# Small row transfers issued by SyncE, and the second channel mix two slots behind the first, in a four-layer spectral network on one core

**Profile.** The page is one execution under the profiler, slowest core; times in us unless marked ns, Lnnn a source line. Parts: engine busy times, 40 slices in busy tenths (PEclk is TensorE's granted clock), DMA queues, the critical chain, the costliest instruction groups (busy, mean ns, idle before and its releaser), DMA issues.

```text
span 2149.6 us, 71373 instructions
## 1 busy us (share of the span) xinstructions
PE 1921.8 (89%) x32224; PEld 1571.3 (73%) x32224; DVE 1153.8 (54%) x2480; ACT 1004.7 (47%) x1644; POOL 444.1 (21%) x423
## 2 busy tenths in 40 slices
PE   5998884798898999999999999998989888898895
PEld 4676662566676999999999999997767666666673
DVE  3676777896755433333333333332666565565663
ACT  4665554666563333333333333332655555555551
POOL 4111103975631000000000000002212111112100
PEclk9999996799998999999999999998999999999997
DMA  9334627415443111111111111115606616625222
GB/s 176 78 67 68 119 66 124 61 24 104 113 121 74 30 30 30 29 29 29 29 29 29 36 39 41 31 37 81 93 13 115 117 25 111 117 44 92 62 62 61
DMA packets 307391, 141.80 MB, mean 66 GB/s; under 512 B 283440, under 2 KB 305712, under 8 KB 307120
## 3 DMA queue, kind: packets, MB, share of 16 engines
q1 hardware_dynamic: 299440, 137.08, 33.8%
q10 hardware_dynamic: 7680, 0.60, 0.3%
HBM read 74.14 MB, written 62.91 MB: 64 GB/s over the span
## 4 chain that ended last, share of the span: by engine, by line
PE 79%; DVE 7%; issue 4%; ACT 3%; SPq 3%; ACTq 2%; DMA 0%; POOL 0%; DVEq 0%; POOLq 0%
PE ps L726 19%; PE ps L741 19%; PE ps L623 9%; PE ps L545 9%; PE ps L559 7%; PE ps L579 6%; PE ps L654 5%; PE ps L526 5%; ACTq L855 2%; DVE xs L1033 2%; SPq L377 1%; DVE xn L1070 1%; DVE xn L1068 1%; PE ps L711 1%; DVE u L1001 1%
## 5 line engine op out<-in xcount | busy, mean ns | idle before, releaser
L1168 DVE TENSOR_TENSOR gl<-g,gh 128x512 fp32r<-128x512 f32 x192 | 156.6, 816 | 477.5 <-ACT gh L930 477.5
L927 ACT ACTIVATE g<-ps,colp 128x512 f32<-128x512 f32 x192 | 132.5, 690 | 529.5 <-PE ps L726 529.5
L1001 DVE TENSOR_TENSOR u<-ps,clamp 64x192 f32<-64x192 f32 (+2 forms) x864 | 365.0, 422 | 24.6
L545 PEld LDWEIGHTS ps<-const,z 128*48 128x48 f32 x8384 | 275.2, 128 | 140.6 <-issue 132.0
L780 ACT ACTIVATE z<-ps 64x512 f32<-64x512 f32 x366 | 234.7, 641 | 154.7 <-PE ps L526 93.9
L545 PE MATMUL ps<-const,z 128*48 128x64 f32 (+1 forms) x8384 | 282.6, 222 | 15.5 <-issue 10.4
L823 ACT ACTIVATE h<-ps,w 113x512 f32<-113x512 f32 (+1 forms) x248 | 162.9, 657 | 255.3 <-PE ps L559 248.1
L1255 POOL COPY xn<-xs 128x512 f32<-128x512 f32 x144 | 151.8, 1090 | 565.3 <-PE ps L526 446.5
L741 PE MATMUL ps<-w2h,gh 128*128 128x384 f32 x768 | 262.0, 341 | 0.0
L741 PE MATMUL ps<-w2h,gl 128*128 128x384 f32 x768 | 258.4, 336 | 0.0
L559 PE MATMUL ps<-zf,w 112*64 112x512 f32 (+1 forms) x992 | 255.4, 587 | 3.3 <-ACT zf L800 1.7
(11 more groups left out here) (73 smaller groups left out, 2444.2 us busy)
## 6 DMA issues: line engine op xcount, KB each, us to landing
after<-xs SPq DMA_DIRECT2D x96, 384.0 KB, 6.3
xs<-after SPq DMA_DIRECT2D x94, 384.0 KB, 8.8
after<-om SPq DMA_DIRECT2D x32, 384.0 KB, 4.3
out<-xs SPq DMA_DIRECT2D x32, 384.0 KB, 6.1
xm<-after SPq DMA_DIRECT2D x30, 384.0 KB, 6.3
xs<-in_x SPq DMA_DIRECT2D x24, 384.0 KB, 8.3
wstage<-in_spectral SPq DMA_DIRECT2D x16, 210.0 KB, 5.8
xs<-in_x SPq DMA_DIRECT2D x4, 768.0 KB, 11.0
```

Of the source, the lines that this page charges most:

```text
L545: mm = pe.matmul(ps[a * SIDE:a * SIDE + BLOCK, F2_BANK, n * L.kh:(n + 1) * L.kh], z[:, g % 2, slot, :], basis(col + a * SIDE, L.kh), start ...
L1001: dve.tensor_tensor(modes(g, to, b, start, size), whole, limited, ALU.subtract).then_inc(u_ready, 1)
L1168: dve.tensor_tensor(gl[:, n % 4, :], g[:, n % 2, :], gh[:, n % 4, :], ALU.subtract).then_inc(g_low, 1)
```

**Starting point.**

| | before |
|---|---|
| median time of 3 runs | 2155.18 us (2154.57 to 2171.66) |
| time of the profiled execution | 2151.44 us |
| its span | 2149.6 us |
| TensorE busy (matmul) | 1921.8 us, 89% |
| VectorE busy | 1153.8 us, 54% |
| ScalarE busy | 1004.7 us, 47% |
| granted TensorE clock, mean | 0.956 |
| chain that ended last | PE 79%, DVE 7%, issue 4%, ACT 3%, SPq 3%, ACTq 2% |

**Reference program.**

```python
xf = rfft2(x)                       # 64 x 33 complex modes for each channel
o1 = relu(xf @ w1 + b1)             # complex product within each block of 48 channels
o2 = softshrink(o1 @ w2 + b2, 0.01)
x  = irfft2(o2) + x                 # 64 x 64 again, with the residual
```

**Modification.** The four small transfers of place_last are issued by SyncE, between the stores and loads of the units, and no longer by ScalarE. In the full layers m2 runs two slots behind m1's spectrum (lag 2) on TensorE and VectorE. The f1 pieces move to slots 3, 5 and 7, the f5 pieces to slots 3 to 8, one in each. The two bursts of group g - 2 stand in slots 1 and 2 of group g, where before the first of a group stood in slot 8 of the next group and the second in slot 1 of the one after. The row statistics of layer 0 move to slots 2 to 8. Layer 1 keeps its order.

```diff
@@ -67,16 +67,16 @@
         self.act, self.shrink, self.norm = act, shrink, norm
         self.full = kh == SIDE
         self.spread = 2 * BATCH if self.full else BATCH
-        self.first_burst = 1 if self.full else 0
 
         sizes = [6, 8, 8, 8, 8, 8, 8, 6, 6] if self.full else [16] * 4
         starts = [sum(sizes[:n]) for n in range(len(sizes))]
         self.groups = list(zip(starts, sizes))
         self.n = len(sizes)
 
-        self.f1_at = [2, 4, 6] if self.full else [1, 2, 3]
+        self.lag = 2 if self.full else 1
+        self.f1_at = [3, 5, 7] if self.full else [1, 2, 3]
         self.centre_at = [0, 1, 1, 2, 3, 3]
-        self.f5_at = [2, 3, 4, 5, 6, 6] if self.full else [1, 1, 2, 2, 3, 3]
+        self.f5_at = [3, 4, 5, 6, 7, 8] if self.full else [1, 1, 2, 2, 3, 3]
 
     def column(self, slot):
 
@@ -144,10 +144,17 @@
 
     if not layer_of(g).full:
         return [(g - 2, r) for r in range(BURSTS)] if t == 0 else []
-    return {1: [(g - 2, 1)], layer_of(g).n - 1: [(g - 1, 0)]}.get(t, [])
-
-
-STATS_AT = {0: (0, 1), 2: (2,), 3: (3,), 4: (4,), 5: (5,), 6: (6,), 7: (7,)}
+    return [(g - 2, t - 1)] if 1 <= t <= BURSTS else []
+
+
+def earlier(g, t, steps):
+
+    if t >= steps:
+        return [(g, t - steps)]
+    return [(g - 1, layer_of(g - 1).n + t - steps)] if g > segment_of(g)[0] else []
+
+
+STATS_AT = {2: (0,), 3: (1, 2), 4: (3,), 5: (4,), 6: (5,), 7: (6,), 8: (7,)}
 
 
 def leads(g):
@@ -401,6 +408,16 @@
                         sp.wait_ge(stored[buffer_of(unit)], LOADS * uses_before(unit) + 2 * 16 * BATCH)
                         load_tile(1, 1)
 
+            def place_last(g):
+
+                sp.wait_ge(v_ready, CHUNKS * (g + 1))
+                sp.wait_ge(last_kept, full_before(g + 1))
+                for b in range(BATCH):
+                    for j in range(2):
+                        row = SIDE + j * HALF
+                        sp.dma_start(v[row:row + 1, g % 2, b], turned_last[b * SIDE:(b + 1) * SIDE, g % 2, j * TWO:(j + 1) * TWO]
+                                     ).then_inc(v_whole, 16)
+
             def wait_stored(unit):
                 sp.wait_ge(stored[buffer_of(unit)], LOADS * (uses_before(unit) + 1))
 
@@ -426,9 +443,17 @@
                         sp.wait_ge(f2_done, groups_before(2 * BLOCKS))
                         sp.dma_start(w2raw[:, :].rearrange("p (k n) -> p k n", k=HC),
                                      w2.rearrange("(k p) n -> p k n", p=P)).then_inc(w2_loaded, 16)
+                    start, end = segment_of(2 * unit)
+                    full = layer_of(2 * unit).full
+                    if full:
+                        if 2 * unit == start:
+                            place_last(start)
+                        place_last(2 * unit + 1)
                     store_unit(unit)
                     if unit + 3 < UNITS and unit != 2 * PAIRS - 1:
                         load_weights(unit + 3)
+                    if full and 2 * unit + 2 < end:
+                        place_last(2 * unit + 2)
                     if unit == 2 * PAIRS - 3:
 
                         wait_stored(unit)
@@ -636,7 +661,7 @@
                         pe.wait_ge(v_whole, LAST_MOVES * full_before(g + 1))
                     if g + 1 == last:
                         pe.wait_ge(res_ready, PARTS * g)
-                    elif layer_of(g).full:
+                    else:
                         pe.wait_ge(z_ready, z_before(min(g + 3, last)))
                 elif g + 1 == last:
                     pe.wait_ge(res_ready, PARTS * g + 1)
@@ -664,40 +689,45 @@
                 for g in range(first, last):
                     L = layer_of(g)
                     for t in range(L.n):
-                        if t:
-                            m1(g, t - 1)
-                        elif g > first:
-                            m1(g - 1, layer_of(g - 1).n - 1)
                         bursts = [r for r in bursts_at(g, t) if r[0] >= first]
                         ahead = at_slot(L.f1_at, t) if g + 1 < last else []
                         behind = at_slot(L.f5_at, t) if g > first else []
-                        if not L.full:
+                        for n in earlier(g, t, 1):
+                            m1(*n)
+                        if L.full:
+                            f2(g, t)
+                            for r in bursts:
+                                f6(*r)
                             for k in ahead:
                                 f1(g + 1, k)
-                        f2(g, t)
-                        for r in bursts[0:1]:
-                            f6(*r)
-                        if L.full:
+                        else:
+                            for r in bursts[0:1]:
+                                f6(*r)
                             for k in ahead:
                                 f1(g + 1, k)
+                            f2(g, t)
                         for k in behind:
                             f5(g - 1, k)
-                        if t:
-                            m2(g, t - 1)
-                        elif g > first:
-                            m2(g - 1, layer_of(g - 1).n - 1)
-                        for r in bursts[1:]:
-                            f6(*r)
+                        for n in earlier(g, t, L.lag):
+                            m2(*n)
+                        if not L.full:
+                            for r in bursts[1:]:
+                                f6(*r)
                 g = last - 1
-                m1(g, layer_of(g).n - 1)
-                f6(g - 1, L.first_burst)
-                m2(g, layer_of(g).n - 1)
-                for r in range(L.first_burst + 1, BURSTS):
-                    f6(g - 1, r)
+                m1(g, L.n - 1)
+                if L.full:
+                    m2(g, L.n - 2)
+                    m2(g, L.n - 1)
+                    f6(g - 1, 0)
+                else:
+                    f6(g - 1, 0)
+                    m2(g, L.n - 1)
                 for k in range(CHUNKS):
+                    if k == 2:
+                        if L.full:
+                            f5_last(g)
+                        f6(g - 1, 1)
                     f5(g, k)
-                    if k == 1 and L.full:
-                        f5_last(g)
                 for r in range(BURSTS):
                     f6(g, r)
 
@@ -845,16 +875,6 @@
                                ps[:, inverse_bank(g, k), :].rearrange("p (c h) -> p h c", h=SIDE), ACT.Copy,
                                scale=layer_of(g).inverse).then_inc(v_ready, 1)
 
-            def place_last(g):
-
-                act.wait_ge(v_ready, CHUNKS * (g + 1))
-                act.wait_ge(last_kept, full_before(g + 1))
-                for b in range(BATCH):
-                    for j in range(2):
-                        row = SIDE + j * HALF
-                        act.dma_start(v[row:row + 1, g % 2, b], turned_last[b * SIDE:(b + 1) * SIDE, g % 2, j * TWO:(j + 1) * TWO]
-                                      ).then_inc(v_whole, 16)
-
             def split(m):
 
                 act.wait_ge(wpart_loaded, 16 * (m + 1))
@@ -873,14 +893,10 @@
                         ahead = at_slot(L.f1_at, t) if g + 1 < last else []
                         behind = at_slot(L.f5_at, t) if g > first else []
                         if L.full:
-                            if t == L.f5_at[-1] + 1 and g > first:
-                                place_last(g - 1)
                             for k in late:
                                 f1(g + 1, k, PIECES[2:3])
-                        if t:
-                            m1(g, t - 1)
-                        elif g > first:
-                            m1(g - 1, layer_of(g - 1).n - 1)
+                        for n in earlier(g, t, 1):
+                            m1(*n)
                         if not L.full:
                             for k in ahead:
                                 f1(g + 1, k, PIECES[0:2])
@@ -895,10 +911,9 @@
                                 f1(g + 1, k, PIECES[2:4])
                         for k in behind:
                             f5(g - 1, k)
-                        if L.norm and t:
-                            m2(g, t - 1)
-                        elif L.norm and g > first:
-                            m2(g - 1, L.n - 1)
+                        if L.norm:
+                            for n in earlier(g, t, L.lag):
+                                m2(*n)
                         if g == 1 and 1 <= t <= WPARTS:
                             split(t - 1)
                 g = last - 1
@@ -907,8 +922,6 @@
                     m2(g, layer_of(g).n - 1)
                 for k in range(CHUNKS):
                     f5(g, k)
-                if layer_of(g).full:
-                    place_last(g)
 
             def turn(r, i, k):
 
@@ -1113,10 +1124,13 @@
                 g = last - 1
                 if norm:
                     f6(g - 1, 0)
-                m2(g, layer_of(g).n - 1)
-                f6(g - 1, BURSTS - 1)
```

(7 more changed lines are left out.)

**After the run.** Run time went down by 2.7%.

The change makes the kernel faster: 2101.42 us (median of 4 runs, 2095.25 to 2106.04) against 2156.65 us of the kernel before, a ratio of 0.9728 with a 95% interval of 0.9673 to 0.9782. That is 55 us less, of which 45 us were forecast.

A forecast was written before the change was run, and what follows sets the result against it. TensorE was taken as the bound in the three full-spectrum layers, busy 89% of the span. Terms of -50 -10 -5 (clock) +15 +5 = -45 us gave a forecast of 2110 us, range 2080 to 2142.

The forecast's parts named there:

- The wait for h goes, 50 us: Full-spectrum layers: nearly all of the second mix's 49.5 us of waiting for h, in 28 occurrences, would go.
- Bursts wait 10 us less, and 15 us come back as the wait for the landing: +5 us: Full groups: some of 16.7 us of burst waits goes (-10); bursts waiting for the small transfers cost +15 us.
- the discount for half of the groups: Landing wait of about 1 us in 24 groups, 24 us, taken as 15: half might find SyncE and queue faster.
- A slow clock gives back 5 us: TensorE: a smoother stream of work wins back some slow clock, -5 us.
- At the end of layer 0, 5 us lost behind large loads: End of layer 0: SyncE may be busy with eight large loads when the last row is due, +5 us once.
- The strongest way to a slower kernel: SyncE issues small transfers late; every burst waits up to 7.0 us; about 2215 us; slower by over 1%: chance 0.07.
- the terms of waiting: The forecast's terms for TensorE's waits: -50, -10, +15 and +5 us.

**Why the prediction was right, and which of its terms were not.**

The main cause of the measured outcome is that ScalarE no longer issues the four small transfers of each full group. In the kernel before, these issues held ScalarE for some 2.4 us in each of 24 groups, and TensorE waited for what ScalarE copies: 49.5 us in 28 waits of the second mix for h, the first mix's result. With the issuer moved to SyncE and nothing else, the kernel took 2088.06 us against 2153.66 us; with the whole change but ScalarE issuing again, 2136.22 us, only 17 us less than the kernel before.

- *The wait for h goes, 50 us.* It went, as forecast. The forecast gave two reasons, SyncE's issuing and the lag of two slots. Only the first takes the time away. With the lag and ScalarE issuing, TensorE waited 2.0 us for h but 54.2 us for zf, the copied result of the second transform, because the first mix stands one step earlier and needs what ScalarE copies behind its issues. With SyncE issuing and lag 1, the wait for h was 3.5 us.
- *Bursts wait 10 us less, and 15 us come back as the wait for the landing: +5 us.* This step missed. The wait did not stay near 16.7 + 5 us but rose to 33.0 us in 23 occurrences, 1.4 us each: +16.3 us. That issue and landing take longer than the work in front of the burst was right (about 1 us in each group was forecast), but the discount for half of the groups was not: there were 23 such waits in 24 groups. With the last two pieces of the inverse transform one slot earlier the wait fell by 23.0 us and the gain over the kernel before rose from 55.2 to 76.7 us (2073.84 us), by about the wait.
- *A slow clock gives back 5 us.* This term was mis-sized. The same 32,224 matmuls were busy for 31.9 us less. The mean granted clock rose from 0.956 to 0.970, in layers 2 and 3 from 0.94 to 0.97, and busy time there fell from 569.8 to 551.1 us. An estimate by the clock alone, 569.8 x 0.94 / 0.97, gives 552.2 us for that stretch. In the kernel before, a burst behind a pause of 2.75 us ran 3.29 us at a granted clock of 0.50, that is 1.2 GHz; in the kernel after, one behind 5.18 us also ran 3.29 us at 0.50, but one behind 2.14 us ran 1.93 us at 1.00, that is 2.4 GHz. So not every pause brings the lower clock. The Trainium skill, "TensorE: Matmul & The Clock Gate", section "What's actually happening", states these two states and that idle time leads to the lower one; the trace agrees with its bursts at 0.50 behind 2.75 and 5.18 us of pause. No run held the waits fixed and changed the clock, so how much of the 31.9 us is clock is inferred from the granted clock, not isolated.
- *At the end of layer 0, 5 us lost behind large loads.* This did not happen. SyncE was through with the eight loads at 331.6 us and issued the last transfers at 335.02, as soon as v was there; the 5.18 us that the burst waits are the issues and the landing. From the timeline of the kernel after:

```profile
317.19 14.43 SPq L384 DMA_DIRECT2D xs<-after  x8
...
334.40 0.60 ACT L874 ACTIVATE v<-ps 128x512 f32<-128x512 f32 x1 [0.34 <-PE ps L648]
335.02 3.11 SPq L418 DMA_DIRECT2D v<-turned_last  x4
...
339.53 3.29 PE L679 MATMUL ps<-v,const 32*64 32x384 f32 x32 [5.18 <-issue]
```

- *Layer 1 was not in the sum.* I overlooked that its order changes. It is worth 5 to 14 us: with the old order put back the whole change gained 41.5 us on the kernel before (2112.18 us) where it had gained 55.2; with only SyncE issuing, the gain is 65.6 us without and 70.7 us with the new order of layer 1. The intervals of each pair overlap, but the stage itself is 287.0 to 291.8 us in the five traces with the new order and 296.7 to 304.5 us in the three with the old one.
- *Waits that the sum put at nothing.* With the change the second mix waited 11.1 us until VectorE had finished u, the second mix's earlier results, where it had no such wait before, and the first mix waited 7.2 us for zf, where it was 1.7 us.
- *The strongest way to a slower kernel, transfers late behind stores and loads in SyncE's order,* did not come. Issued by SyncE, the small transfers landed in a median of 1.9 us, at most 3.7 us, where those that ScalarE issued took at most 7.0 us.

So the time, 2101 us for 2110, is right because misses offset each other: idle time of TensorE fell by 24.3 us where the terms of waiting gave 40, busy time fell by 31.9 us where the clock term gave 5. In parts, each gain taken against the kernel before beside it: SyncE's issuing alone gives 66 us and layer 1's order 5 to 14 us, and the new slots with the lag take 16 to 24 us back (from a gain of 70.7 to 55.2 us with layer 1's new order, from 65.6 to 41.5 us with its old one). The late last inverse transform explains about that much: with its last two pieces one slot earlier the gain is 76.7 us. Run side by side, that kernel, with new slots and lag, took 2073.84 us, and the one with the old slots and lag 2079.87 us; so it is in the main this one place, and not the new slots as a whole, that cost the time. In layer 0 a further part may be the statistics on VectorE in their new slots, since 9.5 of the 11.1 us for which the second mix waits for u lie there; that was not run by itself.

**What to carry to other kernels.**

Count the issuing of transfers as work of the engine that issues them, and move it from an engine whose results the bottleneck waits for to one that computes nothing. A deeper software pipeline at one consumer does not hide a stall of its producer when another consumer stands one step earlier: look for the first reader of the stalled engine. When a producer moves later in a schedule, add up issue and landing behind it and leave that many slots before the reader; and read a diff for stages that it touches beside the ones it names.

**What the runs showed of the hardware.**

Four issues of 6 KB take longer (2.42 us) than one such transfer takes to land. From the lists of transfers, before and then after (KB each, median us to landing):

```profile
v<-turned_last ACTq DMA_DIRECT2D x96, 6.0 KB, 1.9
```

```profile
v<-turned_last SPq DMA_DIRECT2D x96, 6.0 KB, 1.9
```

The Trainium skill, "DMA: Bandwidth & Descriptors", section "Issuing engines are not separate DMA queues", says that transfers issued by several engines run on the same 16 DMA engines, and that spreading them saves only the sequencer's time to initiate them, usually small beside the transfer. The equal medians, 1.9 us from either queue, are in line with the first part, which no run here tests by itself. On the second the trace differs in what it means for a kernel: the issue of one of these transfers takes a median of 0.6 us, a third of its landing, and moving the issues off ScalarE alone made the kernel 66 us faster.

The longest landing of a small transfer was 7.0 and 6.7 us in the two kernels where ScalarE issued them, and 3.3 to 4.4 us in the six where SyncE did. Why is not shown. The median of 2.8 us that the forecast took for ScalarE's transfers holds from 1600 to 2100 us; over the whole run theirs is 1.9 us as well.
